# Summing six pairs of scan products on GpSimd instead of in TensorE's accumulation

## The chip, the cores and the metric

One core of a Trainium2 chip runs the whole program. The metric is the device time of one launch in microseconds; lower is better.

## The reference

The input is a feature map x of 4 x 128 x 128 x 256, float32. Two layers are added to it in turn. The first is a group norm, a layer norm and a selective scan block; the second is a diffusion layer of depthwise convolutions and five steps of an update, which the change does not touch. What matters here is the scan:

```python
def step(h, inp):
    u_t, d_t, B_t, C_t = inp
    dA = jnp.exp(d_t[..., None] * A)
    h = dA * h + (d_t * u_t)[..., None] * B_t[:, None, :]
    y = jnp.einsum('bdn,bn->bd', h, C_t)
    return (h, y)
...
return ys.transpose(1, 0, 2) + u * D
```

There are 16384 tokens in each of 4 images, 512 inner channels and 16 states (n) for each channel. The output y of a token is a sum over the 16 states of state times C.

## The kernel before

**Chunks, halves and units.** The scan layer works on chunks of T = 512 tokens, 128 chunks in all (32 for each image). The 512 inner channels are KD = 4 blocks of 128 partitions, split into two halves of MH = 2 blocks. A unit is one half and one state, that is a tile of 128 partitions by 2 x 512 numbers. A chunk has NU = 32 units: units 0 to 15 are the 16 states of half 0, units 16 to 31 those of half 1. Every engine runs one loop of turns, 32 to a chunk (`slots()`), each turn v handling unit v and a piece of the layer's other work for the chunks next to it. The engines are tied by semaphores alone, and each keeps the order in which its instructions are written.

**A unit.** TensorE spreads B over the partitions (`spread_B`, L837, into PSUM tile B_ps, one buffer; in turn v it does unit v + 2, after VectorE has used B_ps of unit v + 1). ScalarE makes dA (`make_dA`, L555, into dA_ps). VectorE multiplies du by B (`make_dBu`, L751, in turn v for unit v + 1) and scans (`scan`, L762) into one of HH = 6 buffers of hh. GpSimd multiplies the states by C (`make_hC`, L512) into one of HC = 4 buffers of hc. TensorE adds hc to the output's sum in y_ps by a product with the identity (`add_y`, L845, in turn v for unit v - 3, two matmuls of 512 columns, each recorded twice in the trace). After the sixteenth unit of a half VectorE reads y_ps (`y_out`, L789): in turn 18 for half 0, in turn 2 of the next chunk for half 1.

**Around it.** The same loops carry the front of the next chunks and the back of the ones before: TensorE's `stage` (L977) has transposes (L865), the input product (L874), the convolution (L886), the product for dt, B and C (L895), the gate (L922) and the output products (L937, L970). They share one PSUM bank, G, so that each has to wait until ScalarE has copied what stood there. Within a turn TensorE's order is: B_ps of a later unit, `add_y`, then the stage; only the first unit of a half is added behind the stage. GpSimd also multiplies by the gate (turns 3 and 4), takes powers for the two norms (turns 13 and 25), scales and shifts the input (turns 20 and 21), splits B and C (22 and 24) and makes du (26 and 27).

Of the kernel before, what the change touches and what calls it, by code (L numbers as in the profile page):

```python
# [8 lines left out]
ALU = mybir.AluOpType  # L9
# [21 lines left out]
def token_mixer(nc, a, debug=False):  # L31
# [19 lines left out]
    with ctx:  # L51
# [166 lines left out]
        with ExitStack() as layer0:  # L218
            mixer_layer(nc, a, layer0, locals())
# [6 lines left out]
def mixer_layer(nc, a, ctx, env):  # L226
# [7 lines left out]
    def sb(name, shape, dt=F32):  # L234
        return ctx.enter_context(nc.sbuf_tensor(name, shape, dt))

    def signal(name, per):
        return Signal(ctx.enter_context(nc.semaphore(name)), per)

    NG = B * NCH  # L240
    MH = KD // 2
    NU = 2 * N
    CG = 4
    HH, HC = 6, 4

    xt = sb("xt", [P, Q, C])
    gy = sb("gy", [P, Q, C])
# [26 lines left out]
    hc = sb("hc", [P, HC, MH, T])  # L274
# [57 lines left out]
    dBu_done = signal("dBu_done", NU)  # L332
    scan_done = signal("scan_done", NU)
    hC_done = signal("hC_done", NU)
    y_acc = signal("y_acc", NU)
    y_evac = signal("y_evac", KD)
    z_mm = signal("z_mm", KD)
# [22 lines left out]
    def wait(eng, sig, t, k):  # L360
        if t >= 0:
            eng.wait_ge(sig.sem, t * sig.per + k)

    def wait_unit(eng, sig, v):
        if v >= 0:
            eng.wait_ge(sig.sem, v + 1)

    def is_chunk(t):
        return 0 <= t < NG
# [4 lines left out]
    def place(v):  # L374

        t, i = v // NU, v % NU
        h, n = i // N, i % N
        return t, i, h, n, slice(MH * h, MH * (h + 1))

    def slots():  # L380
        for g in range(-2, NG + 2):
            for s in range(NU):
                yield g, s, g * NU + s

    @block.sync
    def _(sp):
# [46 lines left out]
    def _(pool):  # L433
        tt = nc.gpsimd.tensor_tensor
# [3 lines left out]
        def rstd(t, mv, out, shift, got_mv, eps_added, done, normed):  # L438
            wait(pool, got_mv, t, 1)
            wait(pool, normed, t - 1, 1)  # L440
            tt(out[:], mv[:, :, 1], eps[:], ALU.add).then_inc(eps_added.sem, 1)
            wait(pool, eps_added, t, 1)
            tt(out[:], out[:], minus_half[:, 0:Q], ALU.pow).then_inc(done.sem, 1)
            wait(pool, done, t, 1)
            tt(shift[:, 0], mv[:, :, 0], out[:], ALU.mult).then_inc(done.sem, 1)
            wait(pool, done, t, 2)
            tt(shift[:, 1], zeros[:, 0:Q], shift[:, 0], ALU.subtract).then_inc(done.sem, 1)

        def split_rest(t):
            wait(pool, bc_split, t, 1)  # L450
            tt(bc_rest[:], xd[0:DT0, :], bc_high[:], ALU.subtract).then_inc(bc_rested.sem, 1)

        def split_low(t, v):
            wait(pool, bc_middle, t, 1)
            wait_unit(pool, hC_done, v - 1)
            tt(bc3[4 * N:6 * N, t % 2], bc_rest[4 * N:6 * N, :], bc_mid[4 * N:6 * N, :],
               ALU.subtract).then_inc(bc_ready.sem, 1)
            wait(pool, bc_ready, t, 1)
# [7 lines left out]
        def group_scale(t):  # L466
            wait(pool, x_loaded, t, 16)
            wait(pool, xn_T, t - 1, KC)
            tt(groups(gy), groups(xt), per_group(gn_scale, t // NCH), ALU.mult).then_inc(gn_scaled.sem, 1)

        def group_shift(t):
            wait(pool, gn_scaled, t, 1)
            tt(groups(gy), groups(gy), per_group(gn_shift, t // NCH), ALU.add).then_inc(gn_done.sem, 1)

        def gate(t, m0, m1):
            wait(pool, zs_done, t, 1)
            for m in range(m0, m1):
                wait(pool, y_evac, t, m + 1)
                tt(xs[:, t % 2, m], xs[:, t % 2, m], zs[:, m], ALU.mult).then_inc(yg_done.sem, 1)  # L479

        def front_arg(t):

            wait(pool, delta_done, t, 1)
            wait(pool, decay0_done, t - 1, 1)
            tt(decay_arg[:], delta[:, t % 2, :, 0].unsqueeze(2).broadcast_to([P, KD, N]), decay[:], ALU.mult
               ).then_inc(arg_done.sem, 1)

        def front_du(t, i):
            half = slice(MH * i, MH * (i + 1))
            tt(du[:, t % 2, half], delta[:, t % 2, half], xs[:, t % 2, half], ALU.mult).then_inc(du_done.sem, 1)  # L490

        def first_states(t, h):

            half = slice(MH * h, MH * (h + 1))
            if h == 0:
                wait(pool, b0_evac, t, 1)
                wait(pool, du_done, t, 2)
                tt(du_first[:], du[:, t % 2, :, 0].unsqueeze(2).broadcast_to([P, KD, N]),
                   b_first[:].unsqueeze(1).broadcast_to([P, KD, N]), ALU.mult).then_inc(du0_done.sem, 1)
                wait(pool, decay0_done, t, 1)  # L500
            wait(pool, first_put, t - 1, N * (h + 1))
            wait(pool, carry_saved, t - 1, N * (h + 1))
            wait(pool, du0_done, t, 1)
            if first_of_batch(t):
                nc.gpsimd.tensor_copy(h_first[:, half], du_first[:, half]).then_inc(first_done.sem, 1)
                pool.sem_inc(carried.sem, 1)
            else:
                tt(h_first[:, half], decay_first[:, half], carry[:, half], ALU.mult).then_inc(carried.sem, 1)
                wait(pool, carried, t, h + 1)
                tt(h_first[:, half], h_first[:, half], du_first[:, half], ALU.add).then_inc(first_done.sem, 1)  # L510

        def make_hC(v):  # L512

            wait_unit(pool, scan_done, v)
            if v % CG == 0:
                pool.wait_ge(c_loaded[v // CG % 2], 16 * (v // CG // 2 + 1))
            wait_unit(pool, y_acc, v - HC)
            tt(hc[:, v % HC], hh[:, v % HH],  # L518
               c_wide[:, v // CG % 2, v % CG].unsqueeze(1).broadcast_to([P, MH, T]), ALU.mult).then_inc(hC_done.sem, 1)

        for g, s, v in slots():
            f, u = g + 1, g - 1
            if s == 2 and is_chunk(g):
                first_states(g, 1)
            if s == 3 and is_chunk(u):
                gate(u, 0, MH)
            if s == 4 and is_chunk(u):
                gate(u, MH, KD)
            if s == 13 and is_chunk(u):
                rstd(u, mv2, rstd2, shift2, ln2_mv, ln2_eps, ln2_rstd, ln2_norm)  # L530
            if s == 20 and is_chunk(g + 2):
                group_scale(g + 2)
            if s == 21 and is_chunk(g + 2):
                group_shift(g + 2)
            if s == 22 and is_chunk(f):
                split_rest(f)
            if s == 24 and is_chunk(f):
                split_low(f, v)
            if s == 25 and is_chunk(g + 2):
                rstd(g + 2, mv1, rstd1, shift1, ln1_mv, ln1_eps, ln1_rstd, ln1_norm)  # L540
            if s == 26 and is_chunk(f):
                front_arg(f)
                front_du(f, 0)
            if s == 27 and is_chunk(f):
                front_du(f, 1)
            if s == 28 and is_chunk(f):
                first_states(f, 0)
            if is_chunk(g):
                make_hC(v)

    @block.scalar
    def _(act):
# [283 lines left out]
    def _(pe):  # L836
        def spread_B(v):  # L837

            t, i, h, n, half = place(v)
            if i == 0:  # L840
                wait(pe, bc_ready, t, 1)
            wait_unit(pe, dBu_done, v - 1)
            nc.tensor.matmul(B_ps[:], select[:, n, :], bc3[:, t % 2], start=True, stop=True).then_inc(B_ready.sem, 1)  # L843

        def add_y(v):  # L845
            t, i, h, n, half = place(v)
            if n == 0 and h:
                wait(pe, y_evac, t, MH)
            elif n == 0:
                wait(pe, y_evac, t - 1, KD)  # L850
            wait_unit(pe, hC_done, v)
            for k in range(MH):
                last = nc.tensor.matmul(y_ps[:, k], ident[:], hc[:, v % HC, k], start=(n == 0), stop=(n == N - 1))  # L853
            last.then_inc(y_acc.sem, 1)

        def front_T(t, k):
            if k == 0:
# [149 lines left out]
        for g, s, v in slots():  # L1007
            if v == 0:
                spread_B(0)
                spread_B(1)  # L1010
            if is_chunk(g) and v + 2 < NG * NU:
                spread_B(v + 2)
            y = v - 3
            turn = y >= 0 and y < NG * NU
            if turn and y % N:
                add_y(y)
            stage(g, s)
            if turn and y % N == 0:
                add_y(y)

# [778 lines left out]
```

## Time and profile before

| | |
|---|---|
| median of 3 runs | 26727.42 us (26726.87 to 26733.95) |
| the profiled execution | 26730.99 us, of which the trace's span is 26729.1 us |
| TensorE busy (matmul records) | 23698.6 us, 89% |
| VectorE busy | 22926.2 us, 86% |
| ScalarE busy | 13469.1 us, 50% |
| GpSimd busy | 16813.9 us, 63% |

The scan layer takes the first 24 of the page's 40 equal slices, some 16.3 ms; the diffusion layer takes the rest. In the scan layer the chunks repeat almost exactly: over 100 chunks in the middle one took 127.15 us. Matmul records overlap, so that TensorE's busy share says less than the distance from one record's start to the next.

### The profile page before, as it was taken

The page shows a single profiled execution, that of the slowest core. Times are in us where ns is not written, and L with a number is a line of the kernel's source. Part 1 is how long each engine was busy: PE and PEld are TensorE (multiplying, and loading weights), DVE is VectorE, ACT ScalarE, POOL GpSimd, SP SyncE. Part 2 cuts the span into 40 slices and gives each one's busy share as a digit, 9 for nine tenths or more (in the row PEclk, how much of TensorE's full clock was granted, in tenths as well). Part 3 has the DMA queues.
Part 4 walks back from the last instruction along what each step waited for, and adds up shares of the span by engine and source line. Part 5 has one row for each costly group of instructions (what it writes and reads, how often), then busy time and mean ns, then how long its engine had stood idle before and what let it go on. Part 6 is the DMA issues. An engine that isn't in the chain of part 4 may idle for free. (4 is left out here: it accounts for less than half of the span.)

```text
span 26729.1 us, 210573 instructions
## 1 busy us (share of the span) xinstructions
PE 23698.6 (89%) x62228; PEld 10828.6 (41%) x62228; DVE 22926.2 (86%) x19937; ACT 13469.1 (50%) x26394; POOL 16813.9 (63%) x9347
## 2 busy tenths in 40 slices
PE   4999999999999999999999998888888888888888
PEld 2444444444444444444444444333333333333333
DVE  7998999899989998989999988788788878887888
ACT  3666666666666666666666665333233323332332
POOL 3777777777777777777777776444444444444444
PEclk9999999999999999999999999999999999999999
DMA  3222222222222222222222222000000000000000
GB/s 141 80 79 78 79 80 78 79 81 80 78 79 80 79 79 79 80 79 79 79 80 79 78 79 74 22 25 22 24 23 25 25 22 22 25 25 22 22 25 24
DMA packets 475004, 1597.76 MB, mean 60 GB/s; under 512 B 37904, under 2 KB 237968, under 8 KB 338688
## 3 DMA queue, kind: packets, MB, share of 16 engines
q1 hardware_dynamic: 473856, 1584.29, 16.7%
q8 instruction: 497, 8.14, 0.1%
q14 instruction: 651, 5.33, 0.1%
HBM read 1445.74 MB, written 138.41 MB: 59 GB/s over the span
## 5 line engine op out<-in xcount | busy, mean ns | idle before, releaser
L518 POOL TENSOR_TENSOR hc<-hh,c_wide 128x1024 f32<-128x1024 f32 x4096 | 9642.2, 2358 | 3957.8 <-DVE hh L768 3956.3
L768 DVE TENSOR_TENSOR_SCAN hh<-dA_ps,hh 128x1024 f32<-128x1024 f32 x4096 | 9350.2, 2283 | 275.1 <-ACT dA_ps L563 275.1
L853 PE MATMUL y_ps<-hc,ident 128*128 128x512 f32 x16384 | 7883.8, 604 | 0.0
L563 ACT ACTIVATE dA_ps<-delta,decay 128x511 f32<-128x511 f32 x8192 | 5316.3, 681 | 1801.9 <-DVE hh L768 1797.2
L759 DVE TENSOR_TENSOR hh<-du,B_ps 128x1022 f32<-128x1022 f32 x4096 | 4928.8, 1203 | 741.6 <-PE B_ps L843 637.1
L853 PEld LDWEIGHTS y_ps<-hc,ident 128*128 128x128 f32 x16384 | 3167.6, 194 | 2991.4 <-issue 2687.5
L1473 POOL TENSOR_TENSOR q_old<-q_old,src 128x1024 f32<-128x1024 f32 x384 | 1020.9, 2659 | 2565.9 <-DVE q_old L1543 2565.9
L1680 PE MATMUL work_a<-sn,taps 128*128 128x508 f32 (+2 forms) x4608 | 2081.9, 592 | 157.5 <-ACT ot L1379 157.5
L843 PE MATMUL B_ps<-bc,select 96*128 96x512 bf16 x4096 | 1593.9, 389 | 563.5 <-DVE hh L759 550.4
L1680 PE MATMUL work_b<-sn,taps 128*128 128x508 f32 (+2 forms) x4608 | 2009.9, 589 | 41.0 <-issue 29.8
L886 PE MATMUL G<-xi,conv_of 128*128 128x512 f32 x4096 | 1925.3, 592 | 3.0 <-ACT xs L607 2.3
L1550 DVE TENSOR_TENSOR state_ps<-state_ps,q_mid 128x1024 f32<-128x1024 f32 x640 | 787.3, 1230 | 906.6 <-PE state_ps L1659 906.6
L1521 DVE TENSOR_TENSOR q_mid<-c_mid,state_ps 128x2048 f32<-128x2048 f32 x640 | 1462.0, 2284 | 21.1 <-DVE c_mid L1596 0.4
L1680 PEld LDWEIGHTS work_a<-sn,taps 128*128 128x128 f32 x4608 | 867.8, 190 | 1232.5 <-issue 1220.8
L1680 PEld LDWEIGHTS work_b<-sn,taps 128*128 128x128 f32 x4608 | 873.2, 190 | 1134.9 <-issue 1125.2
L1655 PE MATMUL state_ps<-q_mid,ident 128*128 128x512 f32 x1280 | 752.0, 671 | 650.2 <-DVE q_mid L1521 650.2
L1455 POOL TENSOR_TENSOR c_right<-dd,ax 128x1024 f32<-128x1024 f32 x128 | 279.3, 2182 | 1582.3 <-ACT ax L1350 1582.3
L886 PEld LDWEIGHTS G<-xi,conv_of 128*128 128x128 f32 x4096 | 775.9, 190 | 986.5 <-issue 980.1
L843 PEld LDWEIGHTS B_ps<-bc,select 96*128 96x128 bf16 x4096 | 400.8, 98 | 1855.4 <-DVE hh L759 1190.8
L1348 ACT ACTIVATE ax<-work_a,bn_b,bn_s 128x512 f32<-128x512 f32 x256 | 199.0, 777 | 1702.0 <-PE work_a L1680 1702.0
L937 PE MATMUL G<-out_w,xs 128*128 128x256 f32 x4096 | 1052.5, 380 | 1.9 <-POOL xs L479 1.2
L1443 POOL TENSOR_TENSOR chan<-dd,ay 128x1024 f32<-128x1024 f32 x128 | 303.9, 2374 | 1152.0 <-ACT dd L1332 1152.0
(200 smaller groups left out, 36349.7 us busy)
## 6 DMA issues: line engine op xcount, KB each, us to landing
c_wide<-c_dram SPq DMA_DIRECT2D x1024, 1024.0 KB, 4.6
xh<-x_dram SPq DMA_DIRECT2D x240, 384.0 KB, 4.9
stat_x<-in_x SPq DMA_DIRECT2D x32, 2048.0 KB, 7.4
xt<-in_x SPq DMA_DIRECT2D x128, 512.0 KB, 5.7
xr<-in_x SPq DMA_DIRECT2D x128, 512.0 KB, 5.7
x_dram<-x SPq DMA_DIRECT2D x128, 512.0 KB, 6.7
xres<-x_dram SPq DMA_DIRECT2D x128, 512.0 KB, 5.8
out<-ot SPq DMA_DIRECT2D x128, 512.0 KB, 3.5
```

Source lines behind the costliest of these rows:

```text
L518: tt(hc[:, v % HC], hh[:, v % HH], c_wide[:, v // CG % 2, v % CG].unsqueeze(1).broadcast_to([P, MH, T]), ALU.mult).then_inc(hC_done.sem, 1)
L563: last = nc.scalar.activation(dA_ps[:, v % 2, k, 1:T], delta[:, t % 2, m, 1:T], ACT.Exp, scale=decay[:, m, n:n + 1])
L759: tt(hh[:, v % HH, :, 1:T], du[:, t % 2, half, 1:T], B_ps[:, 1:T].unsqueeze(1).broadcast_to([P, MH, T - 1]), ALU.mult).then_inc(dBu_done.s ...
L768: nc.vector.tensor_tensor_scan(states, dA_ps[:, v % 2].rearrange("p k t -> p (k t)"), states, 0.0, ALU.mult, ALU.add).then_inc(scan_done.s ...
L843: nc.tensor.matmul(B_ps[:], select[:, n, :], bc3[:, t % 2], start=True, stop=True).then_inc(B_ready.sem, 1)
L853: last = nc.tensor.matmul(y_ps[:, k], ident[:], hc[:, v % HC, k], start=(n == 0), stop=(n == N - 1))
L886: last = nc.tensor.matmul(G[:], conv_of[:, m, tap, :], xi[:, m, tap:tap + T], start=(tap == 0), stop=(tap == TAPS - 1))
L937: last = nc.tensor.matmul(G[:, at:at + C], xs[:, t % 2, m, q * P:(q + 1) * P], out_w[:, m, :], start=(m == 0), stop=(m == KD - 1))
L1473: tt(flat(q_old[:]), flat(q_old[:]), flat(src[:, par]), ALU.add).then_inc(old_sourced.sem, 1)
L1521: tt(q_mid[:, 0:2].rearrange("p c k r w -> p c (k r w)"), c_mid[:, par, 0:2].rearrange("p c k r w -> p c (k r w)"), twice(h), ALU.mult).th ...
L1550: tt(new, new, flat(q_mid[:, OWN]), ALU.add).then_inc(sums.sem, 1)
L1680: mm = nc.tensor.matmul(out[:, k, r0:r1, w0:w1], taps[:, conv, k, 3 * i + j, :], sn[:, k, r0 + i:r1 + i, w0 + j:w1 + j], start=(n == 0), s ...
```

## The change

In six units of a chunk, the second ones of the pairs (6, 7), (8, 9), (10, 11), (14, 15), (18, 19) and (28, 29), GpSimd makes the product with C and then adds the product of the unit in front to it (`sum_pair`). TensorE adds the pair's sum to y_ps in the turn of the second unit, and adds nothing for the first. A new semaphore, pair_summed, tells TensorE that the sum is there, and it is what GpSimd's own buffer hc waits for where its last reader was the sum. y_acc rises by 2 for a pair, so that it still counts units. Apart from the pairs, TensorE's `add_y` of the last unit of each half (15 and 31) moves one turn forward: to turn 17 instead of 18, and to turn 1 instead of 2, ahead of that turn's stage.

```diff
+    PAIRED = (7, 9, 11, 15, 19, 29)
...
+    pair_summed = signal("pair_summed", len(PAIRED))
...
+    def joins_next(v):
+
+        return v % NU + 1 in PAIRED
+
+    def wait_pair(eng, v):
+
+        t, s = v // NU, v % NU
+        eng.wait_ge(pair_summed.sem, t * len(PAIRED) + PAIRED.index(s) + 1)
...
-            wait_unit(pool, y_acc, v - HC)
+            if v >= HC and joins_next(v - HC):
+                wait_pair(pool, v - HC + 1)
+            else:
+                wait_unit(pool, y_acc, v - HC)
...
+        def sum_pair(v):
+
+            wait_unit(pool, hC_done, v)
+            tt(hc[:, v % HC], hc[:, v % HC], hc[:, (v - 1) % HC], ALU.add).then_inc(pair_summed.sem, 1)
...
                 make_hC(v)
+                if s in PAIRED:
+                    sum_pair(v)
...
-            wait_unit(pe, hC_done, v)
+            if i in PAIRED:
+                wait_pair(pe, v)
+            else:
+                wait_unit(pe, hC_done, v)
...
-            last.then_inc(y_acc.sem, 1)
+            last.then_inc(y_acc.sem, 2 if i in PAIRED else 1)
...
-            y = v - 3
-            turn = y >= 0 and y < NG * NU
-            if turn and y % N:
-                add_y(y)
+            ahead = [v - 3, v - 2] if s % N == 1 else [] if s % N == 2 else [v - 3]
+            turns = [y for y in ahead if 0 <= y < NG * NU and not joins_next(y)]
+            for y in turns:
+                if y % N:
+                    add_y(y)
             stage(g, s)
-            if turn and y % N == 0:
-                add_y(y)
+            for y in turns:
+                if y % N == 0:
+                    add_y(y)
```

The names in the rows of order below are: B_ps the spread B, y_ps the output's sum, G the shared bank; xs with out_w is the output product, xi with conv_of the convolution, xnT with in_w and gy with ident the gate, the transposes and the input product. A pair x2 stands for the two matmuls of one unit.

TensorE, turns 9 to 11 of a chunk in the middle, before:

```order
L843 MATMUL B_ps<-bc3,select 128x512
L853 MATMUL y_ps<-hc,ident 128x512 x2
L937 MATMUL G<-out_w,xs 128x256
L940 MATMUL G<-skip_ident,xnT 128x128 x2
L937 MATMUL G<-out_w,xs 128x256 x3
L843 MATMUL B_ps<-bc3,select 128x512
L853 MATMUL y_ps<-hc,ident 128x512 x2
L937 MATMUL G<-out_w,xs 128x256
L940 MATMUL G<-skip_ident,xnT 128x128 x2
L937 MATMUL G<-out_w,xs 128x256 x3
L843 MATMUL B_ps<-bc3,select 128x512
L853 MATMUL y_ps<-hc,ident 128x512 x2
```

and after:

```order
L864 MATMUL B_ps<-bc3,select 128x512
L961 MATMUL G<-out_w,xs 128x256
L964 MATMUL G<-skip_ident,xnT 128x128 x2
L961 MATMUL G<-out_w,xs 128x256 x3
L864 MATMUL B_ps<-bc3,select 128x512
L877 MATMUL y_ps<-hc,ident 128x512 x2
L961 MATMUL G<-out_w,xs 128x256
L964 MATMUL G<-skip_ident,xnT 128x128 x2
L961 MATMUL G<-out_w,xs 128x256 x3
L864 MATMUL B_ps<-bc3,select 128x512
L910 MATMUL G<-xi,conv_of 128x512 x2
```

The additions of unit 6 (turn 9) and unit 8 (turn 11) are gone; the one between them is unit 7's, which now adds the sum of 6 and 7.

TensorE, from turn 31 to turn 2 of the next chunk, before:

```order
L843 MATMUL B_ps<-bc3,select 128x512
L853 MATMUL y_ps<-hc,ident 128x512 x2
L922 MATMUL G<-xnT,in_w 128x512 x2
L843 MATMUL B_ps<-bc3,select 128x512
L853 MATMUL y_ps<-hc,ident 128x512 x2
L865 MATMUL G<-ident,gy 128x128 x4
L843 MATMUL B_ps<-bc3,select 128x512
L853 MATMUL y_ps<-hc,ident 128x512 x2
L865 MATMUL G<-ident,gy 128x128 x4
L843 MATMUL B_ps<-bc3,select 128x512
L853 MATMUL y_ps<-hc,ident 128x512 x2
L874 MATMUL G<-xnT,in_w 128x512 x2
```

and after:

```order
L864 MATMUL B_ps<-bc3,select 128x512
L946 MATMUL G<-xnT,in_w 128x512 x2
L864 MATMUL B_ps<-bc3,select 128x512
L877 MATMUL y_ps<-hc,ident 128x512 x2
L889 MATMUL G<-ident,gy 128x128 x4
L864 MATMUL B_ps<-bc3,select 128x512
L877 MATMUL y_ps<-hc,ident 128x512 x4
L889 MATMUL G<-ident,gy 128x128 x4
L864 MATMUL B_ps<-bc3,select 128x512
L898 MATMUL G<-xnT,in_w 128x512 x2
```

Unit 28's addition no longer stands ahead of the last gate product, and unit 31's stands beside unit 30's, ahead of the second transpose, where it stood behind it and behind a B_ps.

GpSimd, turns 6 to 16, after (before, the run of products with C is unbroken but for the four rows of the norm):

```order
L532 TENSOR_TENSOR hc<-hh,c_wide 128x1024 x4
L538 TENSOR_TENSOR hc<-hc 128x1024
L532 TENSOR_TENSOR hc<-hh,c_wide 128x1024 x2
L538 TENSOR_TENSOR hc<-hc 128x1024
L532 TENSOR_TENSOR hc<-hh,c_wide 128x1024 x2
L538 TENSOR_TENSOR hc<-hc 128x1024
L532 TENSOR_TENSOR hc<-hh,c_wide 128x1024
L452 TENSOR_TENSOR rstd<-mv,eps 128x4
L454 TENSOR_TENSOR rstd<-rstd,minus_half 128x4
L456 TENSOR_TENSOR shift<-mv,rstd 128x4
L458 TENSOR_TENSOR shift<-zeros,shift 128x4
L532 TENSOR_TENSOR hc<-hh,c_wide 128x1024 x3
```

The rows hc<-hc are the sums of units 7, 9 and 11.

## Rows read from the trace of the kernel before

**Rows 1.** The page's head and its first part.

```profile
span 26729.1 us, 210573 instructions
...
PE 23698.6 (89%) x62228; PEld 10828.6 (41%) x62228; DVE 22926.2 (86%) x19937; ACT 13469.1 (50%) x26394; POOL 16813.9 (63%) x9347
```

**Rows 2.** Groups by line, 4000 to 10000 us: busy us, mean ns, idle before.

```profile
L518 POOL TENSOR_TENSOR hc<-hh,c_wide 128x1024 f32<-128x1024 f32 x1510 | 3554.6, 2358 | 1462.3 <-DVE hh L768 1462.3
L768 DVE TENSOR_TENSOR_SCAN hh<-dA_ps,hh 128x1024 f32<-128x1024 f32 x1509 | 3444.7, 2283 | 101.0 <-ACT dA_ps L563 101.0
...
L759 DVE TENSOR_TENSOR hh<-du,B_ps 128x1022 f32<-128x1022 f32 x1510 | 1817.1, 1203 | 254.6 <-PE B_ps L843 236.4 <-issue 13.7
...
L490 POOL TENSOR_TENSOR du<-delta,xs 128x1024 f32<-128x1024 f32 x94 | 221.2, 2353 | 0.0
...
L473 POOL TENSOR_TENSOR gy<-gy,gn_shift 128x1024 f32<-128x1024 f32 x48 | 94.4, 1967 | 0.0
```

**Rows 3.** The page's costliest groups, an addition in place of the diffusion layer.

```profile
L1473 POOL TENSOR_TENSOR q_old<-q_old,src 128x1024 f32<-128x1024 f32 x384 | 1020.9, 2659 | 2565.9 <-DVE q_old L1543 2565.9
```

**Rows 4.** Waits, 4000 to 10000 us: total us, times, longest us.

```profile
DVE xs L794 <- PE y_ps L853: 227.0, 95, 3.4
```

**Rows 5.** Busy time by engine in 128 us, about one chunk.

```profile
4000.00:4128.00 128.00, 117.75 (x334) 55.88 (x333) 114.67 (x88) 82.01 (x178) 96.30 (x57) 0.99 0.22 79
```

**Rows 6.** Timeline, VectorE, products with B of units 5, 6, 11 to 13: start us, us.

```profile
8012.10 1.19 DVE L759 TENSOR_TENSOR hh<-du,B_ps 128x1022 f32<-128x1022 f32 x1
...
8015.41 1.19 DVE L759 TENSOR_TENSOR hh<-du,B_ps 128x1022 f32<-128x1022 f32 x1
...
8034.24 1.22 DVE L759 TENSOR_TENSOR hh<-du,B_ps 128x1022 f32<-128x1022 f32 x1 [0.30 <-PE B_ps L843]
...
8038.35 1.22 DVE L759 TENSOR_TENSOR hh<-du,B_ps 128x1022 f32<-128x1022 f32 x1 [0.69 <-PE B_ps L843]
...
8042.46 1.22 DVE L759 TENSOR_TENSOR hh<-du,B_ps 128x1022 f32<-128x1022 f32 x1 [0.69 <-PE B_ps L843]
```

**Rows 7.** Timelines of TensorE, ScalarE and VectorE, turns 17 to 22 of that chunk.

```profile
8064.19 1.88 PE L853 MATMUL y_ps<-hc,ident 128*128 128x512 f32 x4
...
8067.84 1.88 PE L853 MATMUL y_ps<-hc,ident 128*128 128x512 f32 x4
8069.56 1.88 PE L886 MATMUL G<-xi,conv_of 128*128 128x512 f32 x4
...
8079.01 3.66 PE L895 MATMUL G<-xs,xp_w 128*112 128x512 f32 x8 [1.25 <-ACT z2T L675]
...
8071.47 0.69 ACT L607 ACTIVATE xs<-G,conv_b 128x512 f32<-128x512 f32 x1 [2.34 <-PE G L886]
...
8069.76 1.41 DVE L794 SCALAR_TENSOR_TENSOR xs<-xs,skip_D,y_ps 128x512 f32<-128x512 f32 x2 [1.96 <-PE y_ps L853]
...
8082.93 1.22 DVE L759 TENSOR_TENSOR hh<-du,B_ps 128x1022 f32<-128x1022 f32 x1 [1.81 <-PE B_ps L843]
```

**Rows 8.** The same timelines, turn 31 to turn 2 of the next chunk.

```profile
8119.31 1.88 PE L853 MATMUL y_ps<-hc,ident 128*128 128x512 f32 x4
...
8130.31 0.81 PE L865 MATMUL G<-ident,gy 128*128 128x128 f32 x4 [3.09 <-ACT xnT L586]
...
8131.34 3.25 PE L853 MATMUL y_ps<-hc,ident 128*128 128x512 f32 x4
...
8119.29 0.58 ACT L660 COPY zs<-G 128x512 f32<-128x512 f32 x1 [1.68 <-PE G L922]
...
8122.95 0.58 ACT L660 COPY zs<-G 128x512 f32<-128x512 f32 x1 [1.68 <-PE G L922]
...
8129.59 2.29 DVE L768 TENSOR_TENSOR_SCAN hh<-dA_ps,hh 128x1024 f32<-128x1024 f32 x1 [1.89 <-ACT dA_ps L563]
...
8134.63 0.75 DVE L794 SCALAR_TENSOR_TENSOR xs<-xs,skip_D,y_ps 128x512 f32<-128x512 f32 x1 [2.75 <-PE y_ps L853]
```

**Rows 9.** Stretches: PE, PEld, DVE, ACT, POOL busy, granted clock, DMA.

```profile
8131.00:8132.00 1.00, 1.00 (x3) 0.59 (x2) 0.88 (x1) 1.00 (x3) 0.04 (x1) 0.50 0.00 0
```

## The prediction

> **What bounds the kernel now.** I read the page's first part, then the groups by line, the waits, and last the timelines of the three engines on one chunk. By the page TensorE and VectorE are both near 90% busy [rows 1], and in 128 us of the scan layer the busy times are 117.75, 114.67, 82.01 and 96.30 us for TensorE, VectorE, ScalarE and GpSimd [rows 5]. So neither engine is bound throughout; what counts is where VectorE, which every unit passes twice, stands idle. A turn in which it waits for nothing takes 3.31 us: product with B to product with B, 8012.10 to 8015.41 [rows 6]. That is less than the sum 1203 + 2283 ns of its two instructions [rows 2], since the records overlap a little. Thirty-two such turns are 105.9 us of the chunk's 127.15 (1510 products with C in 6000 us [rows 2], 32 to a chunk); VectorE's own other work (reading y_ps, moments) takes about 7 more. The remaining 14 us are waits, in two large groups: 236.4 us in 6000 for B_ps [rows 2] and 227.0 us for y_ps [rows 4], which over 47.2 chunks are 5.0 and 4.8 us a chunk, and a third where a scan waits 1.89 us for dA [rows 8].
>
> TensorE's pace is read from starts: the four records of one unit's addition begin at 8067.84, the next product at 8069.56 [rows 7], so an addition costs 1.72 us. Where B_ps, an addition and an output product stand in one turn, the turn takes 4.11 us (8034.24, 8038.35, 8042.46 [rows 6]) and VectorE waits. Every large wait lies behind TensorE, directly or through ScalarE's copies of G.
>
> **What the change removes and adds.** TensorE loses 6 x 1.72 = 10.3 us a chunk. GpSimd gains six additions of 128x1024. The trace has none with exactly these operands. The bounds are 1967 ns for an addition in place with a repeated operand [rows 2] and 2659 ns for the one in place in the diffusion layer [rows 3]; in the scan layer, on the same shape, the product with C takes 2358 and du, with two full inputs, 2353 [rows 2]. I take 2.36 us, by these neighbours: 14.1 us a chunk (11.8 to 16.0). GpSimd then holds 96.3 + 14.1 = 110.4 us of work a chunk, against some 119.5 if the rest of this prediction is right. That is tight, but its results may come late: VectorE's next writer of an hh buffer comes 5 turns after, TensorE's addition 3 turns after the scan. What TensorE's removed time is worth depends on the place, so I go through the chunk in three stretches.
>
> **Turns 9 to 12: 1.2 us.** Units 11, 12 and 13 of B wait 0.30, 0.69 and 0.69 us [rows 6]. The first is caused by turn 8, which the change leaves alone. Without unit 6's addition TensorE has 1.72 us in hand in turn 9, less about 0.6 in which the output product must wait for ScalarE's copy of G (such a copy takes 0.58 [rows 8]), which the addition covered; unit 12's B_ps then comes in time and that step falls from 4.11 to 3.31 (0.8). In turn 10 the sum of 6 and 7 and an output product still stand, and I expect some 0.35 us of wait for unit 13, so a gain of 0.45 more: 4.11 - 3.31 - 0.35. Together 1.2 (0.6 to 1.6). The sum of 6 and 7 has long been made by turn 10.
>
> **Turns 13 to 22: 2.65 us.** VectorE waits 1.96 us for y_ps at 8069.76, because unit 15's addition starts at 8067.84 [rows 7]. With the addition in turn 17 this wait goes, if the sum is there: GpSimd scans on from unit 15's scan end with two instructions of 2.36 us, 7.0 us behind the scan's start, and TensorE reaches turn 17 about 7.9 us behind it, since turns 14 to 17 keep its pace of 3.65 (8064.19 to 8067.84). Then 0.9 us are in hand. But what is late next is the chain convolution, ScalarE's copy at 8071.47, silu with two table loads, transposed z2, the product for dt, B and C at 8079.01, unit 23's B_ps, for which VectorE waits 1.81 us at 8082.93 [rows 7]. From the convolution's end to that product the chain takes 11.5 us whatever VectorE does. So the 1.96 are not worth anything by themselves; the gain is by how much the convolution ends earlier. Its last half stands behind unit 15's addition and, with the lead that the missing unit 10 gives in turn 13, would end near 8068.8 in the clock of these rows; ScalarE is free for the copy at that time too (dA of unit 20, behind scan 18). 8071.47 - 8068.8 = 2.65 us, and the wait at unit 23 stays about 1.7.
>
> **Turn 31 to turn 2: 3.7 us.** Unit 28's addition runs at 8119.31, just when ScalarE copies G for the last gate product (8119.29, 0.58 us) [rows 8]. Without it the gate product starts at 8119.9 instead of 8121.0: 1.1 us, which goes down the chain of the copy at 8122.95, silu, two table loads, dA, to the scan at 8129.59 that waits for dA. Then VectorE waits 2.75 us at 8134.63 for unit 31's addition, begun at 8131.34 behind a transpose that TensorE had waited 3.09 us for [rows 8]; it also takes 3.25 us instead of 1.88, since the granted clock is at 0.50, that is 1.2 GHz, there [rows 9]. The change puts this addition into those 3.09 us of idleness, so the wait goes: on average the two waits for y_ps are 4.83 us a chunk [rows 4], and less the other's 1.96 this one is 2.87. Given back: the input product now waits for ScalarE's copy in turn 3, about 0.3 us that appear in turn 7. 1.1 + 2.87 - 0.3 = 3.7.
>
> **GpSimd's cover.** From turn 19 to 31 it is the fullest: sum of unit 19, scaling, shifting, splits, du, the sum of unit 29. By its 13 products, two sums and two du at some 2.36 us and some 9 us of the rest, unit 31's product is done about 49 us behind scan 19's end, where VectorE spends some 48 us on the same turns before the change; with VectorE 2.65 us earlier GpSimd ends 2 to 4 us behind, and TensorE does not want unit 31 until two turns later. If that cover goes, TensorE waits in turn 1, still ahead of a transpose that comes later anyway.
>
> **Unchanged:** unit 23's wait, the short ones in turns 26 to 30, the diffusion layer (no line of it is touched).
>
> **The sum.** 1.2 + 2.65 + 3.7 = 7.6 us a chunk (rounded), 128 chunks: 973 us. The profiled execution took 26730.99 us, 3.6 above the median; 26731 - 973 = 25758, and 3 less for the median: 25755.
>
> **Weighing a rule.** The product with C keeps 2358 ns on average with VectorE working beside it nearly all the time [rows 2, 5]. The Trainium skill (GPSIMD Engine Reference, Key points) says that GpSimd shares its SBUF interfaces with VectorE and contends with VectorE instructions that have two SBUF inputs. In the scan layer the product with B and the scan each read one input from PSUM (B_ps, dA_ps) [rows 2], so by that rule the sums cost VectorE nothing, and the trace agrees.
>
> **Rivals.**
> 1. *The clock.* The half clock [rows 9] follows TensorE's 3.09 us of idleness [rows 8]. The change shortens that idleness to about 1.5 us but adds short pauses in turns 2, 11, 18 and 21. If TensorE stays at or falls to 1.2 GHz for the next 3.4 us, the input product and what follows lose some 1.7 us, which turns 3 to 7 have no slack for. Gain 5.9, time 25976. Against it: the present pauses of 1.25 us [rows 7] bring no half clock.
> 2. *Handed back by the chain.* If silu's chain does not start earlier (the sum of 14 and 15 later than turn 17 by over 2 us, or the copy late), all of the 2.65 is taken by the wait at unit 23. Gain 4.9, time 26104. For it: the chain ends last today; against it: GpSimd caught up by turn 13 in my sum.
> 3. *More than said.* If the 0.35 and 0.3 us of new waits don't come, and short waits around turns 26 to 30 shrink because additions are fewer, the gain is 9.1: 25566.
> 4. *Slower: the sums and VectorE exclude one another.* A sum reads two SBUF inputs, unlike the product, whose one operand repeats. If VectorE stood still during all of the 14.1 us of sums, a chunk would gain 7.6 and lose 14.1: 832 us more, 27560. It decides from 54% of the sums' time on (7.6 of 14.1). Against it: du, also with two full inputs, is made by GpSimd beside VectorE in every chunk, and takes 2353 ns as the product with C does [rows 2]. The in-place row of 2659 ns [rows 3] speaks for a little of it.
>
> **How the numbers follow.** Forecast 0.60, rival 1 0.13, rival 2 0.11, rival 3 0.11, rival 4 and its like 0.05. The range reaches to rivals 1 to 3: 25560 to 26110, and takes in the bounds of the sum's length. A measurement of this kernel can tell about 0.2% (53 us) from no change, which is 0.4 us a chunk; only a mixture of rivals 2 and 4 lands there. Faster 0.95, same 0.01, slower 0.04.
>
> **What would show it.** In the changed profile: sums near 2.36 us, six a chunk; the chunk near 119.5 us; waits for y_ps close to 0 in place of 4.8 us a chunk; unit 23's B_ps still late by 1.7 us; one 4.11 us step left of two around turn 10; the scan after silu still waiting for dA. I would be wrong if TensorE's additions wait for GpSimd (a new wait on hc by more than a few tenths), if VectorE's instructions are longer than 1203 and 2283 ns, or if the half clock covers more of a chunk than today.

## The result, and the profile after

| | before | after |
|---|---|---|
| median | 26730.68 us (4 runs) | 26113.08 us (4 runs, 26105.16 to 26118.07) |
| ratio to before | 1 | 0.9769 (95% interval 0.9752 to 0.9786) |
| span of the profiled execution | 26729.1 us | 26114.0 us |

The kernel is 618 us faster, 4.8 us a chunk. The forecast was 973 us, 7.6 a chunk, with 26110 as the range's upper end: the time lies 3 us above the range and the gain is 63% of the forecast's.

The page after, head and first part, the answer to [rows 1]:

```profile
span 26114.0 us, 205197 instructions
...
PE 22701.0 (87%) x59156; PEld 10160.8 (39%) x59156; DVE 22885.9 (88%) x19937; ACT 13478.2 (52%) x26394; POOL 18566.6 (71%) x10115
```

GpSimd has 1752.7 us more of work and TensorE 997.6 us less; VectorE has the same work in a shorter span. The groups by line of the same 6000 us as in [rows 2] (busy us, mean ns, idle before; line 532 is the product with C, 789 the scan, 780 the product with B, 538 the new sum, 815 the reading of y_ps):

```profile
L532 POOL TENSOR_TENSOR hc<-hh,c_wide 128x1024 f32<-128x1024 f32 x1572 | 3692.5, 2357 | 579.8 <-DVE hh L789 574.5 <-issue 0.5
L789 DVE TENSOR_TENSOR_SCAN hh<-dA_ps,hh 128x1024 f32<-128x1024 f32 x1571 | 3584.4, 2282 | 128.8 <-ACT dA_ps L584 128.8
...
L780 DVE TENSOR_TENSOR hh<-du,B_ps 128x1022 f32<-128x1022 f32 x1571 | 1887.5, 1201 | 250.4 <-PE B_ps L864 231.3 <-issue 14.3
...
L538 POOL TENSOR_TENSOR hc<-hc 128x1024 f32<-128x1024 f32 x294 | 693.0, 2357 | 23.1
...
L815 DVE SCALAR_TENSOR_TENSOR xs<-xs,skip_D,y_ps 128x512 f32<-128x512 f32 x196 | 135.1, 730 | 0.0
```

Three things stand in them. The sum takes 2357 ns, as forecast. VectorE's instructions are as long as before, 2282 and 1201 ns, so GpSimd's extra work does not slow them. And the waits for y_ps, 227.0 us before [rows 4], are 0.0.

Where the rest went is read from the scans: their starts give the length of each turn. The table has the averages over 100 chunks from the middle of the layer, in us, for the turns whose length changed (all others are the same within 0.01):

| turns | before | after | change | forecast |
|---|---|---|---|---|
| 0, 1, 2 | 3.65 + 5.29 + 7.57 | 3.31 + 4.64 + 4.63 | -3.93 | -3.97 |
| 4, 5, 6 | 3.31 + 3.31 + 3.31 | 3.72 + 3.53 + 3.55 | +0.87 | 0 |
| 7 | 4.09 | 4.60 | +0.51 | +0.3 |
| 10, 11 | 4.09 + 4.09 | 3.31 + 3.90 | -0.97 | -1.2 |
| 17, 18, 21 | 3.65 + 6.69 + 5.23 | 3.31 + 4.63 + 5.00 | -2.63 | -2.65 |
| 25, 26 | 3.31 + 3.65 | 3.36 + 4.93 | +1.33 | 0 |
| a chunk | 127.15 | 122.30 | -4.85 | -7.6 |

4.85 x 128 is 621 us. The three groups with a forecast gain came within 0.25 us of it. Most of what is missing is new time in turns 4 to 7 and in turn 26, where the change takes nothing from TensorE.

**Turn 26.** Two chunks of the changed kernel side by side, TensorE in turns 24 and 25 (B_ps of unit 26, unit 21's addition, the last product for delta). First the usual chunk, then one of the few without the loss:

```profile
5966.12 0.61 PE L864 MATMUL B_ps<-bc,select 96*128 96x512 bf16 x1 [1.81 <-DVE hh L780]
5966.52 3.34 PE L877 MATMUL y_ps<-hc,ident 128*128 128x512 f32 x4
5969.80 1.12 PE L927 MATMUL G<-xd,dt_w 16*128 16x512 f32 x2
...
7922.93 0.39 PE L864 MATMUL B_ps<-bc,select 96*128 96x512 bf16 x1 [1.81 <-DVE hh L780]
7923.16 1.88 PE L877 MATMUL y_ps<-hc,ident 128*128 128x512 f32 x4
7924.97 1.12 PE L927 MATMUL G<-xd,dt_w 16*128 16x512 f32 x2
```

The granted clock of these stretches (PE, PEld, DVE, ACT, POOL busy, then PEclk):

```profile
5968.00:5969.00 1.00, 1.00 (x2) 0.34 (x1) 1.00 (x2) 0.70 (x2) 0.92 (x2) 0.50 0.71 229
7923.00:7924.00 1.00, 1.00 (x3) 0.51 (x4) 1.00 (x1) 0.00 (x0) 1.00 (x1) 1.00 0.00 0
```

Here TensorE is at 1.2 GHz in the first chunk and at 2.4 GHz in the second. The addition takes 3.34 us in place of 1.88, so the product for delta comes 1.5 us later; ScalarE's copy of it, the softplus with its table loads and dA follow, and VectorE's scan of unit 27 waits, in the first chunk 1.70 us and in the second 0.26:

```profile
5977.69 2.29 DVE L789 TENSOR_TENSOR_SCAN hh<-dA_ps,hh 128x1024 f32<-128x1024 f32 x1 [1.70 <-ACT dA_ps L584]
...
7933.06 2.29 DVE L789 TENSOR_TENSOR_SCAN hh<-dA_ps,hh 128x1024 f32<-128x1024 f32 x1 [0.26 <-ACT dA_ps L584]
```

By the trace's clock records a half clock (1.2 GHz) begins in turn 23 or 24 in 93 of the 100 chunks, and in none before. Turns 25 and 26 together take 8.39 us on average in these 93, and 6.96 in the other seven, as before. Unit 18's addition, 1.72 us, is gone from turn 21, where VectorE had been waiting for the B_ps ahead of it anyway. TensorE therefore came to turn 24 earlier and sat idle longer: 1.81 us ahead of unit 26's B_ps, in all 100 chunks, where it had been 0.69 (0.89 in two of 100, which is the figure that the expectation below quotes).

**Turns 4 to 7.** TensorE from turn 1 to turn 3 in the usual chunk: the additions of units 30 and 31, the second transpose, the input products.

```profile
5876.39 3.60 PE L877 MATMUL y_ps<-hc,ident 128*128 128x512 f32 x8
5881.36 0.66 PE L889 MATMUL G<-ident,gy 128*128 128x128 f32 x4 [1.37 <-ACT xnT L607]
5881.85 0.38 PE L864 MATMUL B_ps<-bc,select 96*128 96x512 bf16 x1
5883.43 3.14 PE L898 MATMUL G<-xnT,in_w 128*128 128x512 f32 x4 [1.20 <-ACT xnT L607]
...
5887.30 2.09 PE L898 MATMUL G<-xnT,in_w 128*128 128x512 f32 x4 [0.30 <-ACT xi L623]
```

The 3.09 us of idleness [rows 8] have become 1.37, as forecast, but a second pause of 1.20 follows, and 65 of 100 chunks still have a half clock in turn 2 (the input product at 3.14 us instead of 1.98). Turns 4 to 7 take 15.84 us in these 65 and 14.56 in the other 35. Before, all 100 chunks had a half clock in turn 1 or 2, and the four turns took 14.03. Before, the slow stretch lay under a wait of VectorE that counted only once; now it makes TensorE late for turns 4 to 6.

So the theory is: both losses are the clock. Five chunks of the 100 have no half clock at all. Four of them take 120.09 to 120.11 us, a gain of 7.0; the fifth, 121.34, is the second chunk of an image, and such a chunk takes as long in the kernel with both cures below, which has no half clock. The rival is GpSimd: it is 90% busy now (115.36 us in 128, where [rows 5] had 96.30), and the sum of unit 19 puts off its splits of B and C. The stretch, with its columns as in [rows 5]:

```profile
4000.00:4128.00 128.00, 114.27 (x321) 52.20 (x320) 120.02 (x92) 87.45 (x192) 115.36 (x66) 0.99 0.22 79
```

and ScalarE, which waits 0.58 us for a split just ahead of turn 24, in the usual chunk and, by the second row, in the one without the loss:

```profile
5962.80 0.62 ACT L649 CAST bc<-bc_rest 32x512 bf16<-32x512 f32 x1 [0.58 <-POOL bc_rest L462]
...
7919.61 0.62 ACT L649 CAST bc<-bc_rest 32x512 bf16<-32x512 f32 x1 [0.59 <-POOL bc_rest L462]
```

This wait is 0.57 to 0.61 us in each of the 100 chunks, the seven with turns 25 and 26 at 6.96 us included, which already speaks against it as the cause.

### The profile page after: what moved, and what is told of

Its sections match the earlier page's. It is cut to its first block and busy times, and to the rows that moved or that the text cites. A ratio compares the mean times of both kernels' runs of the same rounds, so it can differ in the third digit from the quotient of the medians.

```text
span 26114.0 us, 205197 instructions
## 1 busy us (share of the span) xinstructions
PE 22701.0 (87%) x59156; PEld 10160.8 (39%) x59156; DVE 22885.9 (88%) x19937; ACT 13478.2 (52%) x26394; POOL 18566.6 (71%) x10115
## 5 line engine op out<-in xcount | busy, mean ns | idle before, releaser
L532 POOL TENSOR_TENSOR hc<-hh,c_wide 128x1024 f32<-128x1024 f32 x4096 | 9621.2, 2357 | 1528.5 <-DVE hh L789 1512.5
L789 DVE TENSOR_TENSOR_SCAN hh<-dA_ps,hh 128x1024 f32<-128x1024 f32 x4096 | 9345.5, 2282 | 341.9 <-ACT dA_ps L584 341.9
L877 PE MATMUL y_ps<-hc,ident 128*128 128x512 f32 x13312 | 6430.0, 607 | 0.0
L877 PEld LDWEIGHTS y_ps<-hc,ident 128*128 128x128 f32 x13312 | 2591.3, 195 | 2412.5 <-issue 2262.1
L538 POOL TENSOR_TENSOR hc<-hc 128x1024 f32<-128x1024 f32 x768 | 1810.1, 2357 | 60.2
L898 PE MATMUL G<-xnT,in_w 128*128 128x512 f32 x2048 | 1101.9, 665 | 195.6 <-ACT xnT L607 152.8
```

Source lines behind the costliest of these rows:

```text
L532: tt(hc[:, v % HC], hh[:, v % HH], c_wide[:, v // CG % 2, v % CG].unsqueeze(1).broadcast_to([P, MH, T]), ALU.mult).then_inc(hC_done.sem, 1)
L538: tt(hc[:, v % HC], hc[:, v % HC], hc[:, (v - 1) % HC], ALU.add).then_inc(pair_summed.sem, 1)
L789: nc.vector.tensor_tensor_scan(states, dA_ps[:, v % 2].rearrange("p k t -> p (k t)"), states, 0.0, ALU.mult, ALU.add).then_inc(scan_done.s ...
L898: last = nc.tensor.matmul(G[:], in_w[:, k, m * P:(m + 1) * P], xnT[:, t % 3, k], start=(k == 0), stop=(k == KC - 1))
```

## The experiments

### The loss of turn 26: clock or GpSimd

One pair fewer takes the work off both engines:

```diff
-    PAIRED = (7, 9, 11, 15, 19, 29)
+    PAIRED = (7, 9, 11, 15, 29)
```

> The pair (18, 19) is taken back: GpSimd makes five sums, TensorE adds units 18 and 19 each in its own turn. Theory (the clock): in the changed kernel TensorE's granted clock falls to 1.2 GHz in turn 23 or 24 of nearly every chunk, behind a pause of 1.81 us that was 0.89 before; the last product for delta then comes late, and the scan of unit 27 waits 1.28 us more for dA (4.93 us in place of 3.65). With unit 18's addition back in turn 21 TensorE's pause is short again: no half clock there, the step back at 3.65 us, and the rest as in the changed kernel, which makes 1.33 x 128 = 170 us less: 25943 us. Rival (GpSimd's lateness: unit 19's sum puts off the splits and du): the same time, since the sum is gone here too; the next run tells them apart. Rival (unit 18's addition was worth something in turn 21): unit 23's B_ps comes later than 5.00 us a step, and the time is 26113 or more.

Measured: 25912.39 us, ratio to before 0.9694 (0.968 to 0.9709), 201 us less than with six pairs. Turn 26 takes 3.65 us again, turn 21 still 5.00, and TensorE's pause ahead of unit 26's B_ps is 0.69 us again:

```profile
8062.75 0.39 PE L864 MATMUL B_ps<-bc,select 96*128 96x512 bf16 x1 [0.69 <-DVE hh L780]
8062.98 1.88 PE L877 MATMUL y_ps<-hc,ident 128*128 128x512 f32 x4
```

The second kernel keeps all six sums and fills only TensorE's time:

```diff
+        def keep_busy(n):
+
+            for j in range(n):
+                nc.tensor.matmul(y_ps[0:64, j % MH], zeros[:, 0:64], in_w[:, 0, 0:T], start=False, stop=False,
+                                 skip_group_check=True)
...
+            if s == 21 and is_chunk(g):
+                keep_busy(2)
             stage(g, s)
```

> The changed kernel with all six pairs, and in turn 21 TensorE gets two matmuls of 512 columns whose stationary operand is zero (64 columns), which add nothing, at the place where unit 18's addition was. GpSimd's work stays as in the changed kernel. The clock: the half clock in turns 23 and 24 goes, the step of turn 26 falls from 4.93 to 3.65 us, 170 us less in all: 25943. GpSimd's lateness: nothing changes on GpSimd, so 26113 or a little more.

Measured: 25901.61 us, 0.969 (0.9675 to 0.9704). Nothing was taken from GpSimd, and the whole loss of turn 26 is gone. The filler, two matmuls that add zero, stands where unit 18's addition stood, and the same addition in turn 24 is at full clock:

```profile
7687.45 1.93 PE L883 MATMUL y_ps<-in_w,zeros 128*64 128x512 f32 x4
...
7697.36 0.39 PE L864 MATMUL B_ps<-bc,select 96*128 96x512 bf16 x1 [0.75 <-DVE hh L780]
7697.59 1.88 PE L877 MATMUL y_ps<-hc,ident 128*128 128x512 f32 x4
```

No chunk of either kernel has a half clock in turns 23 and 24, and turn 26 is 3.65 us in both. That settles turn 26: it was the clock, and GpSimd's sum of unit 19 costs nothing that these runs can tell (the two intervals overlap). Both gained 30 to 40 us more than the 170 that were expected: only a third of the chunks had the half clock of turn 2, where two thirds had it in the changed kernel, though nothing near turn 2 is different. Why that is, no run shows.

### The loss of turns 4 to 7

The same filler, in turn 1 between units 30 and 31:

```diff
             for y in turns:
+                if s == 1 and y % NU == NU - 1:
+                    keep_busy(2)
                 if y % N:
                     add_y(y)
```

> The changed kernel, with the same two matmuls of zeros in turn 1 between the additions of units 30 and 31, where TensorE pauses 1.37 us. The clock: the half clock of turn 2, which 66 of 100 chunks have, goes; turns 4 to 7 took 15.40 us on average and 14.57 in the chunks without it, so 0.8 x 128 = 105 us less: 26010. Rival (the input product waits for ScalarE's copies in turns 2 and 3, whatever the clock): turns 4 to 7 stay at 15.4 and the time at 26113.

Measured: 25942.75 us, 0.9706 (0.9692 to 0.972), 170 us less than the changed kernel. Turns 4 to 6 are 3.31, 3.31 and 3.35 us, turn 7 stays at 4.60, and no chunk has a half clock in turn 2:

```profile
7636.89 1.93 PE L883 MATMUL y_ps<-in_w,zeros 128*64 128x512 f32 x4
7638.75 1.98 PE L877 MATMUL y_ps<-hc,ident 128*128 128x512 f32 x4
...
7642.12 1.98 PE L904 MATMUL G<-xnT,in_w 128*128 128x512 f32 x4 [0.73 <-ACT xnT L607]
```

So turns 4 to 6 were the clock, and the 0.51 us in turn 7 were not: by the rows above they fit the input products' waits for ScalarE's copies and TensorE's backlog behind them, the step that was forecast at 0.3. The run gained more than the 105 us because turn 26 also fell, from 4.93 to 4.30 us: 47 chunks had a half clock in turns 23 and 24 in place of 93, with the pause of 1.81 us there in all 100. What moved them is not shown.

Both cures together, five pairs and the filler in turn 1:

> Five pairs (unit 18 added by itself again) and the two matmuls of zeros in turn 1: both half clocks gone together. The clock: turn 26 at 3.65 us, and turns 4 to 7 at 14.57 us in place of 15.40; a chunk of 120.1 us, as the few chunks of the changed kernel have it that show no half clock (120.09 to 120.11). From 25912, 0.5 x 128 = 64 us less: 25848. If the two half clocks give the same time back only once, it is 25912 or more.

Measured: 25854.28 us, 0.9671 (0.9657 to 0.9685). A chunk takes 120.14 us, no chunk of the 100 has a half clock, and the 128 us beside [rows 5] show a granted clock of 1.00:

```profile
4000.00:4128.00 128.00, 118.10 (x342) 55.03 (x341) 120.89 (x93) 85.72 (x189) 113.14 (x65) 1.00 0.22 79
```

This is 878 us less than before, 7.0 us a chunk, and a chunk takes what those of the changed kernel take that have no half clock. So it is what the forecast's mechanism gives without the clock. The other 0.6 of the 7.6 are turn 11 (0.59 us over 3.31 where 0.35 was forecast), turn 7 (0.51 in place of 0.3), and roundings.

### The two parts of the change by themselves

Only the moves of units 15 and 31, no pairs:

```diff
-    PAIRED = (7, 9, 11, 15, 19, 29)
+    PAIRED = ()
```

> No pairs: only units 15 and 31 are added a turn earlier. The wait for y_ps in turn 2 goes (2.87 us a chunk), while turns 3 to 7 give some 0.3 to 1.4 back. In turn 17 TensorE now has units 14 and 15 and a convolution piece, so unit 20's B_ps comes late and the convolution ends when it did: of the 2.0 us of wait for y_ps in turn 18 nothing is kept. In all 1.5 to 2.6 us a chunk, 190 to 330 us: 26400 to 26540. If the moves alone made the whole gain: 26113.

Measured: 26628.78 us, 0.9962 (0.9948 to 0.9977): 102 us, less than the 190 expected at least. The clearest lesson is in turns 18 to 21. VectorE, then TensorE:

```profile
8015.90 1.22 DVE L780 TENSOR_TENSOR hh<-du,B_ps 128x1022 f32<-128x1022 f32 x1 [0.53 <-PE B_ps L864]
...
8024.35 2.29 DVE L789 TENSOR_TENSOR_SCAN hh<-dA_ps,hh 128x1024 f32<-128x1024 f32 x1 [0.61 <-ACT dA_ps L584]
8029.08 1.22 DVE L780 TENSOR_TENSOR hh<-du,B_ps 128x1022 f32<-128x1022 f32 x1 [2.44 <-PE B_ps L864]
...
8010.33 3.60 PE L877 MATMUL y_ps<-hc,ident 128*128 128x512 f32 x8
8013.77 1.88 PE L910 MATMUL G<-xi,conv_of 128*128 128x512 f32 x4
...
8025.16 3.66 PE L919 MATMUL G<-xs,xp_w 128*112 128x512 f32 x8 [2.42 <-ACT z2T L696]
```

The wait for y_ps is gone, and three others have taken its place: turns 18 to 21 are 5.37 + 3.31 + 4.00 + 5.86 = 18.54 us, and before they were 6.69 + 3.31 + 3.31 + 5.23 = 18.54. That fits the prediction's reading that the chain of the convolution, silu and the product for dt, B and C sets this stretch. In turn 2 the 2.94 us are gained, and turns 4 to 7 give back 2.08 (all 100 chunks with the half clock of turn 2), where 0.3 to 1.4 was expected.

Only the pairs, no moves:

```diff
-            ahead = [v - 3, v - 2] if s % N == 1 else [] if s % N == 2 else [v - 3]
+            ahead = [v - 3]
```

> The six pairs without the moves: unit 15 is added in turn 18 and unit 31 in turn 2, as before the change. Theory: the move of unit 15 is worth nothing once unit 14 is gone from turn 17, since the convolution's last half ends at the same time and VectorE's wait for y_ps stays away (turn 18 at 4.63 us); the move of unit 31 is worth the wait of turn 2 (some 2.9 us) less what turns 4 to 7 lose to the half clock (1.4). A chunk of 122.3 + 1.6 = 123.9 us: 26313. Rival: turn 18's wait of 2.06 us comes back too and the chain with it: 26500 or more.

Measured: 26222.0 us, 0.9809 (0.9792 to 0.9825), some 109 us slower than the whole change and 91 faster than expected. Turn 2 takes 7.27 us and turn 18 5.22, so a wait for y_ps of 0.59 stays where none was expected, and turn 21 takes 5.23. Turns 4 to 6 are at 3.31 and turn 7 at 4.03, about as expected. What made the run faster than expected is turn 26, for which the loss of the whole change had been carried over: it takes 3.74 us, not 4.93. The reading of y_ps, 4000 to 10000 us:

```profile
L815 DVE SCALAR_TENSOR_TENSOR xs<-xs,skip_D,y_ps 128x512 f32<-128x512 f32 x196 | 137.8, 745 | 147.1 <-PE y_ps L877 147.1
```

Turn 26 is the place to look twice. Unit 18's addition is gone here too, and TensorE pauses 1.81 us ahead of unit 26's B_ps in all 100 chunks, just as in the whole change. Yet only six chunks have a half clock in turn 24. A chunk without one; the last two rows are stretches of 1 us with the columns of [rows 9], and the granted clock is 1.00 in both:

```profile
8105.24 0.39 PE L864 MATMUL B_ps<-bc,select 96*128 96x512 bf16 x1 [1.81 <-DVE hh L780]
8105.47 1.88 PE L877 MATMUL y_ps<-hc,ident 128*128 128x512 f32 x4
...
8105.00:8106.00 1.00, 0.76 (x3) 0.50 (x4) 1.00 (x2) 0.00 (x0) 1.00 (x1) 1.00 0.00 0
8106.00:8107.00 1.00, 1.00 (x4) 0.28 (x2) 1.00 (x1) 0.00 (x0) 0.86 (x2) 1.00 0.00 0
```

So the long pause is not enough for a half clock, though none came without it: the nine kernels with 0.9 us or less at that place have no half clock in turns 23 and 24.

The pairs bring 511 us by themselves and the moves 102, and the whole, 618, is about their sum. That is in part luck, since the half clocks differ between the three kernels: turns 23 and 24 have one in 93 chunks of the whole change, in six with the pairs alone and in none with the moves alone.

### Other pairs

> Six pairs at other places: second units 5, 9, 11, 15, 25 and 29, no filler. Unit 4's addition is gone from turn 7, where unit 9's B_ps waits 1.29 us, and unit 24's from turn 27, ahead of the chain of gate products; units 6 and 18 are added by themselves again. TensorE's turns as the bound: turn 7 falls from 4.60 to some 3.4, turn 9 from 3.71 to 3.31, turn 11 keeps 3.9 or less, turns 28 to 31 fall from 14.47 towards 13.3, and the scan that waits for dA in turn 1 follows the gate: up to 1.2 more. In all 3.0 to 4.0 us a chunk below the five pairs' 120.63: 25912 - 450 = 25460 (25400 to 25560). If GpSimd, with a sum between the gates and one before du, is late: TensorE waits for hc in turns 8 and 28 and it is 25700 or more. If a half clock appears at a new place: some 150 us more.

The edit is `PAIRED = (5, 9, 11, 15, 25, 29)`. Measured: 26194.27 us, 0.9799 (0.9784 to 0.9813), 81 us slower than the change and 634 above the upper end of what was expected. Several steps of that expectation failed. Turn 7 kept its 4.60 us: unit 4's addition stands behind unit 9's B_ps in TensorE's turn, so taking it away cannot bring that B_ps forward. And in turn 27 the addition of unit 24 had covered a wait for ScalarE's copy of G. Without it TensorE pauses twice in a row, a half clock begins there in 97 of 100 chunks, and turn 28 takes 4.67 us in place of 3.51. Beside these two, all 100 chunks have the half clock of turn 2, so that turns 4 to 6 take 1.0 us more than with five pairs; and turn 9 fell by 0.40 us as expected, but turns 10 and 11, behind unit 6's addition that is back in turn 9, rose by 0.52. Turn 27:

```profile
7848.60 0.63 PE L979 MATMUL G<-ident,z 128*128 128x128 f32 x4 [1.62 <-ACT b_first L671]
7849.06 0.38 PE L864 MATMUL B_ps<-bc,select 96*128 96x512 bf16 x1
7850.58 2.08 PE L994 MATMUL G<-z2T,proj_w 128*128 128x512 f32 x2 [1.14 <-ACT z2T L696]
7852.45 1.62 PE L997 MATMUL G<-ident,xr 128*128 128x128 f32 x8
```

With the filler in turn 1:

> The kernel of the run before with the two matmuls of zeros in turn 1. If turn 2 still has its half clock in a third of the chunks or more, some 60 us less than the run before; if turns 4 to 7 now have room for it, the same time.

Measured: 25883.53 us, 0.9682 (0.9668 to 0.9697): 311 us less, not 60. Turns 4 to 6 fell to 3.31, 3.31 and 3.35 us, and the half clock of turn 27 went from 97 chunks to 27 with nothing changed near it. Neither of the two outcomes that were expected was this one.

The backlog that makes turn 7 late has to be shortened ahead of turn 7. The pair (2, 3) takes unit 2 from turn 5, `PAIRED = (3, 7, 9, 11, 15, 29)`:

> The changed kernel with the pair (18, 19) replaced by the pair (2, 3). TensorE's backlog over turns 3 to 6 makes unit 9's B_ps in turn 7 late by 1.29 us, whatever is done in turn 7 itself (the run with unit 4 gone from turn 7, behind that B_ps, kept it). Unit 2's addition stands in turn 5, ahead of it: without it the backlog is 1.72 us shorter, less 0.6 for ScalarE's copy of G, so turn 7 falls from 4.60 to some 3.5 us. From the five pairs' 25912: 1.1 x 128 = 141 us less, and up to 60 more since turns 4 to 6 can then take the half clock of turn 2: 25710 to 25770. If GpSimd, whose gates stand in turns 3 and 4 beside the new sum, is late: TensorE or the output products wait, 25900 or more. If a pause brings a half clock at a new place, 150 us more.

Measured: 25842.06 us, 0.9666 (0.965 to 0.9682), 72 us above the range that was expected. Turn 7 is 3.80 us, 0.8 less, not 1.1; turns 4 and 5 are 3.84 and 3.48, since 50 of 100 chunks have the half clock of turn 2. With the filler:

> The same with the two matmuls of zeros in turn 1: no half clock in turn 2, turns 4 to 6 at 3.31 and turn 7 at some 3.5 us: from 25854, 141 us less: 25713. The chance that this is the fastest of all runs so far is high; if the run before already has turns 4 to 6 at 3.31, the two are the same.

Measured: 25736.02 us, 0.9627 (0.9612 to 0.9641), the fastest of all: 377 us less than the change and 999 less than before. No half clock in the 100 chunks, turns 3 to 6 at 3.31 us and turn 7 at 3.64; a chunk takes 119.21 us. The groups of 4000 to 10000 us beside [rows 2]:

```profile
L789 DVE TENSOR_TENSOR_SCAN hh<-dA_ps,hh 128x1024 f32<-128x1024 f32 x1610 | 3676.7, 2284 | 75.5 <-ACT dA_ps L584 75.5
L780 DVE TENSOR_TENSOR hh<-du,B_ps 128x1022 f32<-128x1022 f32 x1611 | 1935.4, 1201 | 170.6 <-PE B_ps L864 151.3 <-issue 14.5
L815 DVE SCALAR_TENSOR_TENSOR xs<-xs,skip_D,y_ps 128x512 f32<-128x512 f32 x202 | 139.5, 733 | 0.0
```

VectorE's waits for TensorE and ScalarE are 226.8 us in 6000, and before they were 337.4 in those two rows and 227.0 for y_ps [rows 2, 4].

## Why the prediction was wrong

The sign was right, and what the change gains at its three places came within 0.25 us at each. The size was not: the sum put the clock at nothing, and it cost 2.2 us a chunk. Step by step:

- **The bound** (VectorE's waits behind TensorE, 3.31 us a turn without one): right. The gains and losses in the table are such waits. Two readings were loose: from the convolution's end to the product for dt, B and C it is 7.6 us by [rows 7], and the 11.5 us reach to unit 23's product with B; and 227.0 us over 47.2 chunks are 4.81, not 4.83. Neither moves the sum by more than 0.02 us.
- **The sum's price**, 2.36 us: 2357 ns.
- **Turns 9 to 12, 1.2 us**: 0.97. Turn 10 fell by 0.78 as forecast; turn 11 kept 0.59 us of wait where 0.35 was forecast.
- **Turns 13 to 22, 2.65 us**: 2.63, with unit 23's wait still there. That y_ps's wait is worth nothing by itself is what the run with the moves alone shows: 18.54 us for turns 18 to 21 with and without that wait. That the earlier convolution is what brings the gain fits the rows, and no run moves it by itself.
- **Turn 31 to turn 2, 4.0 us before the giving back**: 3.93. **Given back, "about 0.3 us that appear in turn 7"**: this is the first step that failed. Turn 7 lost 0.51 and turns 4 to 6 another 0.87, which were the half clock; the filler in turn 1 took nearly all of the 0.87 away and left the 0.51.
- **"Unchanged: ... the short ones in turns 26 to 30"**: the second step that failed, and the larger: 1.33 us a chunk in turns 25 and 26. The argument in rival 1 that "the present pauses of 1.25 us bring no half clock" had no room for this: removing unit 18 from turn 21 lengthened a pause from 0.69 to 1.81 us three turns later, at a place for which no pause was worked out. The pair-only run shows that this pause does not always bring a half clock, so its cost in a given order of work could not have been read from the pause alone.
- **Rival 1** named the cause, with 1.7 us and one place. There were two places, and together they cost 2.2 us a chunk (0.87 + 1.33), which with some 0.45 of turns 7 and 11 is nearly all of the missing 2.75. The half clock covers 6.1 us of a chunk, where it covered 4.3 before: the sign that the prediction had named for being wrong. The range had been built to reach to each rival singly, at its own price; the clock at two places was outside it by 3 us.
- **Rival 2** (handed back by the chain) gives nearly the measured time, 26104, and did not happen: turns 17 to 21 kept their 2.63 us. A time that fits is no proof of a mechanism.
- **Rival 3**: the short waits in turns 28 to 31 did not shrink at all (14.47 us with and without the change), and the new waits of turns 7 and 11 came. **Rival 4**: VectorE's instructions did not become longer. The Trainium skill (GPSIMD Engine Reference, Key points) says that GpSimd contends with VectorE instructions in a 2-port performance mode or with two SBUF inputs. The scan and the product with B have one input in PSUM each, and the trace agrees: 2282 and 1201 ns with GpSimd at 90%.
- **GpSimd's cover**: held. The sum of unit 19 cost nothing measurable, and no addition of TensorE shows a wait for hc; its weight loads wait for it at most 0.3 us, 10.7 us in the 6000.

What stays open is why a half clock begins in one chunk and not in another with the same pause, as in the two chunks shown above. Behind the same 1.81 us it came in 93, 47 and six of 100 chunks of three kernels whose order of work differs only in turns 1, 2, 17 and 18. The runs show that changes elsewhere in the chunk move it, no more.

## What to carry to other kernels

Taking work from an engine that others wait for pays where it stood ahead of what they wait for. Where it stood behind it, it buys a pause, and on TensorE a pause can cost the clock: two matmuls of zeros (1.86 us from their start to the next product's) in one turn made this kernel 170 to 210 us faster, and three variants with other pairs 58, 106 and 311 us. So work out TensorE's pauses of the changed order turn by turn, not only the places where it was late, and put the pairs where the removed addition stands in front of the next B_ps.

## What the runs showed of the hardware that was not expected

- A pause of 1.81 us was followed by a half clock in 93 of 100 chunks of the changed kernel, in 47 with the filler in turn 1 and in six with the pairs alone. The same place with 0.69 to 0.89 us (before, five pairs) or 0.54 to 0.75 (filler in turn 21) never had one in 100 chunks.
- The kernel with pairs 5, 9, 11, 15, 25 and 29 has the half clock at the same point of each chunk, in turn 2 in all 100 chunks and in turn 27 in 97, with 122.88 us a chunk. A filler in turn 1 broke both up (none in turn 2, 27 chunks in turn 27).
- Matmuls with a stationary operand of zeros in 64 columns filled the pause as full ones do: with the filler in turn 1 no chunk of 100 has a half clock in turn 2, and with five pairs beside it the granted clock is 1.00 over the 128 us shown.
